# Gate product one tile ahead; the context's short spectrum read from the long one

**Profile.** The page is one execution under the profiler, slowest core; times in us unless marked ns, Lnnn a source line. Parts: engine busy times, 40 slices in busy tenths (PEclk is TensorE's granted clock), DMA queues, the critical chain, the costliest instruction groups (busy, mean ns, idle before and its releaser), DMA issues.

```text
span 669.7 us, 10592 instructions
## 1 busy us (share of the span) xinstructions
PE 617.0 (92%) x3136; PEld 481.9 (72%) x3136; DVE 513.3 (77%) x1414; ACT 299.8 (45%) x505; POOL 176.4 (26%) x215
## 2 busy tenths in 40 slices
PE   5969999999999999999999995899999999997785
PEld 5758888888888888888888874567667667764552
DVE  5788677768767767867776879688998998998476
ACT  5742643553453363364355363444444444432126
POOL 0333101010010010010101023556455455534405
PEclk9989999999999999999999997899999999999889
DMA  9600000001000000110100043433233233220006
GB/s 361 214 0 17 32 1 32 32 1 31 31 0 31 31 2 30 31 31 0 31 31 2 17 143 105 100 95 95 65 94 92 65 87 85 63 62 20 1 0 251
DMA packets 20335, 40.40 MB, mean 60 GB/s; under 512 B 3952, under 2 KB 4848, under 8 KB 20304
## 3 DMA queue, kind: packets, MB, share of 16 engines
q1 hardware_dynamic: 20304, 40.04, 19.8%
HBM read 23.25 MB, written 4.19 MB: 41 GB/s over the span
## 4 chain that ended last, share of the span: by engine, by line
PE 60%; DVE 24%; issue 8%; POOL 4%; ACT 2%; DVEq 1%; DMA 1%; POOLq 0%; ACTq 0%; SPq 0%
PE ps L421 17%; PE ps L423 17%; PE ps L422 17%; DVE spec L1096 4%; PE ps L593 3%; DVE picked L1114 3%; DVE top L1103 2%; DVE tstat L1286 1%; PE ps L722 1%; PE ps L552 1%; DVE shifted L1109 1%; POOL rstd L1532 1%; DVE cross L1089 1%; POOL wgt L1597 1%; DVE x L1067 1%
## 5 line engine op out<-in xcount | busy, mean ns | idle before, releaser
L1358 ACT ACTIVATE side<-mag,search 128x1376 int8<-128x1376 f32 x64 | 92.5, 1445 | 18.6 <-DVE search L887 13.8
L1350 ACT ACTIVATE s<-ps 128x1376 f32<-128x1376 f32 x16 | 21.1, 1321 | 149.0 <-PE ps L423 146.0
L421 PE MATMUL ps<-wdh,sth 128*128 128x512 f32 (+1 forms) x176 | 72.4, 411 | 0.0
L423 PE MATMUL ps<-wdh,stl 128*128 128x512 f32 (+1 forms) x176 | 70.3, 399 | 0.0
L422 PE MATMUL ps<-wdl,sth 128*128 128x512 f32 (+1 forms) x176 | 69.8, 396 | 0.0
L421 PE MATMUL ps<-wuh,xsh 128*128 128x512 f32 (+1 forms) x168 | 64.6, 385 | 0.0
L423 PE MATMUL ps<-wgh,xsl 128*128 128x512 f32 (+1 forms) x168 | 62.1, 370 | 0.0
L422 PE MATMUL ps<-wgl,xsh 128*128 128x512 f32 (+1 forms) x168 | 62.1, 370 | 0.0
L423 PE MATMUL ps<-wuh,xsl 128*128 128x512 f32 (+1 forms) x168 | 62.1, 370 | 0.0
L422 PE MATMUL ps<-wul,xsh 128*128 128x512 f32 (+1 forms) x168 | 62.1, 369 | 0.0
L421 PE MATMUL ps<-wgh,xsh 128*128 128x512 f32 (+1 forms) x168 | 62.1, 369 | 0.0
(11 more groups left out here) (228 smaller groups left out, 1583.2 us busy)
## 6 DMA issues: line engine op xcount, KB each, us to landing
vhat<-vhat SPq DMA_DIRECT2D x32, 256.0 KB, 3.6
x_all<-xT_dram SPq DMA_DIRECT2D x16, 256.0 KB, 2.8
x_all<-x_dram SPq DMA_DIRECT2D x16, 256.0 KB, 2.7
cx<-ctx_in_dram SPq DMA_DIRECT2D x16, 256.0 KB, 2.8
khat<-khat SPq DMA_DIRECT2D x32, 128.0 KB, 2.3
out_dram<-tout SPq DMA_DIRECT2D x16, 256.0 KB, 2.0
x_all<-w_gateT_dram SPq DMA_DIRECT2D x4, 688.0 KB, 6.2
x_all<-w_upT_dram SPq DMA_DIRECT2D x4, 688.0 KB, 6.3
```

Of the source, the lines that this page charges most:

```text
L421: nc.tensor.matmul(out_ap, lhsT=a[0], rhs=b[0], start=start, stop=False)
L423: return nc.tensor.matmul(out_ap, lhsT=a[1], rhs=b[0], start=False, stop=stop)
L1350: nc.scalar.activation(s[:, p], ps_gate[:, 0:I], ACT.Silu).then_inc(silu_done, 1)
L1358: nc.scalar.activation(side[:], mag[:, p], ACT.Sign, bias=thr[:], scale=-1.0, accum_out=balance[:]).then_inc(balanced, 1)
```

**Old kernel.**

| | before |
|---|---|
| time, median of 3 runs | 672.66 us (671.93 to 672.77) |
| time of the profiled execution | 671.48 us |
| its span in the profile | 669.7 us |
| TensorE (PE) busy | 617.0 us, 92% |
| VectorE (DVE) busy | 513.3 us, 77% |
| ScalarE (ACT) busy | 299.8 us, 45% |
| GpSimd (POOL) busy | 176.4 us, 26% |
| mean granted clock of TensorE | 0.98 of full |

**Task.**

```python
# 1: gated product; the smaller half (by size) of each row is set to zero
s = silu(x @ w_gate.T)                 # 1376 wide
s = zero_smallest_half(s)              # per row, top_k(-|s|, 688)
x = layernorm(x + (s * (x @ w_up.T)) @ w_down.T)

# 2: auto-correlation with the context, 8 heads of 64; Q = x, K = V = ctx
corr = ifft(fft(Q) * conj(fft(K))).real          # along 64 rows
w, idx = top_k(corr, 8); w = softmax(w)
out[t] = sum_i w[i] * V[min(idx[i] + t, 63)]
x = layernorm(x + out)

# 3: product with W and b, plus a low-rank term (rank 32) mixed from 8 experts,
#    whose scale needs the maximum over all tiles
x = layernorm(x @ W.T + b + delta)
```

**Modification.**

- First phase: TensorE's iteration n makes the up product of tile n and the gate product of tile n+1, from a second split copy of the input (`xg`, which lies in the tile that holds the transposed sparse values). ScalarE's silu and magnitude move one tile ahead as well, and the steps of the search change places with the copies and splits of the transposed values.
- Second phase: the context's short spectrum is no longer computed. Its values are the even frequencies of the long spectrum, and DMAs gather them; the columns of the transform's matrices are reordered so that they lie right. The long spectrum is made one tile ahead and kept in four slots.
- The second phase's order: TensorE starts with the correlation and then transposes the weights; a part of the FFN product moves to the next iteration. The norm's apply goes from VectorE to ScalarE, with two small GpSimd steps that prepare it; the mask of the weights goes from VectorE to a subtraction on GpSimd.

The core of the diff:

```diff
-            def swap_khat(m):
-
-                sp.wait_ge(khat_copied, m + 1)
-                sp.dma_start(khat[L:P, 1], khat[0:L, 0]).then_inc(khat_swapped, 16)
-                sp.dma_start(khat[0:L, 1], khat[L:P, 0]).then_inc(khat_swapped, 16)
-
-            def swap_vhat(m, p):
+            def gather_khat(m, q):
+
                 sp.wait_ge(vhat_copied, m * 2 + 2)
-                sp.dma_start(vhat[L:P, p, 1], vhat[0:L, p, 0]).then_inc(vhat_swapped[p], 16)
-                sp.dma_start(vhat[0:L, p, 1], vhat[L:P, p, 0]).then_inc(vhat_swapped[p], 16)
-
-            def serve(m, p):
-
-                swap_khat(m)
-                if not isinstance(m, int) or m + 2 < NT:
-                    load_context(m + 2, p)
-                swap_vhat(m, p)
+                wait(sp, crossed, m)
+                for row in range(2):
+                    low_half, high_half = slice(row, L, 2), slice(L + row, P, 2)
+                    sp.dma_start(khat[row:P:2, 0], vhat[row:P:2, q, row]).then_inc(khat_in, 16)
+                    sp.dma_start(khat[high_half, 1], vhat[low_half, q, row]).then_inc(khat_in, 16)
+                    sp.dma_start(khat[low_half, 1], vhat[high_half, q, row]).then_inc(khat_in, 16)
+
+            def swap_vhat(m, q):
+                p = q % 2
+                wait(sp, spec_ready, m * 2 - 2)
+                sp.dma_start(vhat[L:P, PLAIN + p], vhat[0:L, q]).then_inc(vhat_swapped[p], 16)
+                sp.dma_start(vhat[0:L, PLAIN + p], vhat[L:P, q]).then_inc(vhat_swapped[p], 16)
+
+            def serve(m, q):
+
+                gather_khat(m, q)
+                if not isinstance(m, int) or m + 3 < NT:
+                    load_context(m + 3, (q + 1) % 2)
+                swap_vhat(m, q)
...
-                def gate():
-                    if not a:
+                def gate_next(g):
+                    if not a or isinstance(n, int) and n == NT - 1:
                         return
-                    pe.wait_ge(xt_hi, n + 1)
-                    pe.wait_ge(xt_lo, n + 1)
-                    wait(pe, silu_done, n)
-                    if isinstance(n, int) and n == 0:
-                        first_wide(wg, ps_gate, 0, gate_done)
-                    else:
-                        for g in range(NG):
-                            wide(wg, ps_gate, g, gate_done)
+                    if g == 0:
+                        pe.wait_ge(xg_hi, n + 1)
+                        pe.wait_ge(xg_lo, n + 1)
+                        pe.wait_ge(silu_done, n + 1)
+                    wide(xg, wg, ps_gate, g, gate_done)
...
-                gate()
-                if isinstance(n, int) and n == 1:
-                    up(0)
-                    up(1)
-                    up(2)
+                late = isinstance(n, int) and n == 1
+                up(0)
+                if not late:
                     count_far()
+                up(1)
+                up(2)
+                if late:
+                    count_far()
+                gate_next(0)
+                gate_next(1)
+                if not late:
                     turn_sparse(0)
-                else:
-                    count_far()
-                    up(0)
-                    up(1)
+                gate_next(2)
+                if late:
                     turn_sparse(0)
-                    up(2)
                 turn_sparse(1)
                 down(0, 4)
                 turn_sparse(2)
@@ -650,20 +665,18 @@
...
             def spectra(m, p):
 
-                pe.wait_ge(xc_hi, m * 2 + 2)
-                pe.wait_ge(xc_lo, m * 2 + 2)
+                pe.wait_ge(x1s_hi, m + 1)
+                pe.wait_ge(x1s_lo, m + 1)
                 wait(pe, crossed, m)
-                wait(pe, vhat_copied, m * 2 - 1)
-                three(ps_q, [w[:, 0] for w in dfts], [w[:, p] for w in x1s], True, True)
-                three(ps_k, [w[:, 0] for w in dfts], [w[:, p] for w in cs], True, True).then_inc(qk_done, 1)
+                three(ps_q, [w[:, 0] for w in dfts], [w[:, p] for w in x1s], True, True).then_inc(q_done, 1)
 
             def long_spectra(m, p):
 
-                pe.wait_ge(khat_copied, m + 1)
-                if isinstance(m, int) and m < 2:
-                    wait(pe, vhat_copied, m * 2)
-                else:
-                    pe.wait_ge(spec_ready, m * 2 - 3)
+                pe.wait_ge(cs_hi, m + 1)
+                pe.wait_ge(cs_lo, m + 1)
+                wait(pe, vhat_copied, m * 2)
+                if not isinstance(m, int) or m >= 3:
+                    pe.wait_ge(spec_ready, m * 2 - 5)
                 three_rows(ps_v, [w[:, 1] for w in dfts], [w[:, p] for w in cs], v_done)
...
+                if b:
+                    correlation()
                 if c:
                     turn_weights()
                 if c and not b:
                     base(0)
                 if a:
                     spectra(m, p)
-                if b:
-                    correlation()
                 if beside:
                     beside(0)
                     beside(1)
-                if d and b:
+                if d and not (isinstance(m, int) and m == 3):
+                    ffn_h_low()
+                if d:
+                    if not c:
+                        base(3)
                     turn_x2()
                 if c:
                     weight_spectra()
-                if d and not b:
-                    turn_x2()
-                    base(2 if c else 3)
+                    if not b:
+                        base(2)
+                if d and c:
+                    ffn_h_high()
                 if c and not b:
                     delayed_sum()
-                if d and c:
-                    ffn_h_high()
                 if d:
                     ffn_z()
-                if d and c:
-                    ffn_h_low()
-                elif d:
+                if d and not c:
                     pe.wait_ge(spec_ready, NT * 2)
                     ffn_h_part(ps_first8, slice(0, E), h8_done)
-                if a:
-                    long_spectra(m, p)
+                if a and not (isinstance(m, int) and m + 1 >= NT):
+                    long_spectra(m + 1, 1 - p)
                 if d:
                     ffn_d()
                 if c and b:
                     delayed_sum()
 
+            pe.wait_ge(xs_hi, 1)
+            pe.wait_ge(xs_lo, 1)
+            first_wide(wg, ps_gate, 0, gate_done)
...
                 def delay_picks():
-                    for g in range(TOPN):
-
-                        steps.did(nc.vector.match_replace(out=picked[:, g], in_to_replace=top8[:, g],
-                                                          in_values=corr[:, g], imm_value=GONE))
                     dve.wait_ge(exp_done, m * 2 - 1)
                     steps.did(nc.vector.tensor_reduce(den[:], exp8[:], AX_X, ALU.add))
                     steps.settle()
                     steps.did(nc.vector.reciprocal(rden[:], den[:]))
-
-                def delay_weights():
-
-                    flat = [x[:].rearrange("p g t -> p (g t)") for x in (picked, shifted)]
-                    dve.wait_ge(exp_done, m * 2)
-                    steps.settle()
-                    steps.did(nc.vector.scalar_tensor_tensor(flat[0], flat[0], CUT, flat[1], ALU.is_le, ALU.mult))
+                    wait_apart(dve, exp_done, m * 2)
+                    for g in range(TOPN):
+
+                        steps.did(nc.vector.match_replace(out=picked[:, g], in_to_replace=exp8[:, g],
+                                                          in_values=shifted[:, g], imm_value=0.0))
                     steps.end()
+
 
...
                 if d:
                     norm2_stats()
-                if c:
-                    split_weights()
-                if d:
-                    norm2_apply()
                 if b:
                     delay_peaks()
                 if beside:
                     beside(0)
+                if c:
+                    split_weights()
+                if b:
+                    delay_shifts()
                 if d and b:
                     split_x2()
-                if b:
-                    delay_shifts()
                 if c:
                     weight_product(0)
                     weight_product(1)
@@ -1160,8 +1171,6 @@
                     delay_picks()
                 if beside:
                     beside(1)
-                if b:
-                    delay_weights()
                 if a:
                     cross_product()
...
+                def apply_norm2():
+                    act.wait_ge(rstd2_step, (m - 2) * RSTD2_STEPS)
+                    nc.scalar.activation(x2[:], x2[:], ACT.Identity, bias=shift2[:], scale=rstd[:, 1:2]).then_inc(x2_ready, 1)
...
+                    first = (m - 3) * RSTD2_STEPS
+                    nc.gpsimd.tensor_tensor(rstd[:, 0:1], mv[:, 1:2], eps[:], ALU.add).then_inc(rstd2_step, 1)
+                    pool.wait_ge(rstd2_step, first + 1)
```

(107 more changed lines are left out.)

285 lines of the change are left out of this document (145 added, 140 removed).

**Outcome.** New time over old: 1.0762, so slower.

The changed kernel takes 723.54 us (median of 4 runs, 722.81 to 724.18), the kernel before 672.29 us (671.86 to 672.77): 1.0762 times as long, 95% interval 1.0743 to 1.0780. The profiled execution has a span of 721.7 us against 669.7 us.

A forecast was written before the change was run, and what follows sets the result against it. TensorE was taken to set the first phase's pace, TensorE and VectorE, nearly as full, the second's. Fill and drain 3, short spectrum 11 and waits 8 sum to 22 us: 672.7 to about 651 us, 643 to 662 in 8 of 10 cases.

The forecast's parts named there:

- The middle of the first phase: First phase, 100 to 200 us: TensorE busy all 100 us, no product added or removed, so it stays as it is.
- Most of the 9.9 us of waits for the weights: Second phase: correlation ahead of the transposed weights gives these some 1.8 us more; 8 us of TensorE's waits go.
- The three products of the short spectrum: Second phase: removing three products at 0.23 us saves 0.7 us a tile, 11 us over 16 tiles.
- The fill of the first phase: First phase's start: the next tile's gate covers most of TensorE's 4.6 us wait for VectorE's sparse tile.
- the drain: First phase's last iteration: no next gate hides VectorE's search, giving back about 1.5 us; net 3 us with the fill.
- The tail behind the last weights' spectrum: End of the kernel, behind the last tile: keeps its length.
- The gather of the spectrum by DMA: Second phase: runs a tile ahead and should be off the path.
- The strongest way to the other side: GpSimd's longer list delivers weights over 1.5 us later a tile: 24 us more waiting, 676 us; slower overall given 0.05.

**Why the prediction was wrong.**

The kernel was forecast to fall by about 22 us, to 651 us, and rose by 51 us. Main cause: in the first phase the changed order of ScalarE's and VectorE's lists makes the loop of search, copies and splits longer than TensorE's products, and the iteration goes from 24.28 to 26.76 us, 37.2 of the 52.0 us between the two traces. With the copies and splits put back between the steps of the search and the silu behind its last pass, and the gate product still one tile ahead, the kernel took 683.1 us instead of 723.5. The second cause is in the second phase: the correlation's wait for GpSimd's weights. Without it alone the kernel took 706.8 us, and with both mended 667.1 us, which is below the kernel before (0.9909 of it) but still above the forecast range of 643 to 662.

**The middle of the first phase was to stay as it is, as TensorE sets the pace there and the change adds and removes no product.** This step failed, and by itself it turns the sign. Busy for 100 of 100 us says that TensorE is the limit; it doesn't say by how much. VectorE's list is a loop of its own: it ends the search of one tile, starts the next, waits for ScalarE's four passes over the row, splits the transposed blocks, and only then ends the search. In the kernel before VectorE needed 11.60 us from search start to next search end, in an iteration of 23.80 us (202.93 to 226.73); the rest of its list takes 11.62 us in the changed kernel (223.54 to 235.16), where VectorE sets the pace. So its slack was about 0.6 us (23.80 - 11.60 - 11.62); in the neighbouring iteration, of 24.57 us with 12.06 for the first part, the same sum gives 0.9. The change made the first part 14.82 us long, 3.2 us more, and the iteration 26.44 us, which is 2.6 us more: the 3.2 less the slack.

What the 3.2 us are: 1.1 us is a collision. GpSimd's subtraction of 1.29 us begins together with VectorE's last instruction of a search step, which then takes 1.3 instead of 0.22 us, and the step is on the loop. The collision came with the new order: in the kernel before and in the one with the old order put back, the subtraction begins at another place. With the subtraction moved ahead of the search alone, the kernel took 705.5 us, 18.0 less. The other 2.1 us are the late copies and splits: the first copy of a transposed block stands behind three of the four passes and the silu of the next tile ahead of the fourth. With the silu alone put behind the fourth pass the kernel took 717.9 us, 5.6 less. With the first copy and split alone put forward it took 729.4 us, 5.8 more, as ScalarE then stands up to 3.8 us waiting for the transposes with three passes behind it. So no single item of the order is the cause. What brought the iteration back was the whole order of before; which of its parts would be enough was not tested.

A small part of the price is TensorE's clock. In the changed kernel three iterations in the middle took 27.7 us and not 26.4, with 16.04 us from search start to next search end and not 14.82. In one of them TensorE stood still for 2.00 us ahead of the transposes at 244.30, and the products of 512 columns behind them follow each other at 0.43 us, at the lower level of 1.2 GHz, and later at 0.23 us, at 2.4 GHz. The third transposes, and so the last split, come later by that. In the iteration before it the wait was 1.58 us and the granted clock behind it 1.00. After a wait of 1.98 us at 352 us it stayed at 1.00 too. The chain, and then both windows (length, busy us per engine, clock, DMA share, GB/s):

```profile
244.30 0.63 PE ps L606 x4
244.93 0.38 PE ps L427
245.31 0.43 PE ps L428
...
248.81 0.23 PE ps L428
```

```profile
218.00:222.00 4.00, 4.00 (x22) 3.32 (x22) 1.20 (x5) 3.40 (x6) 0.00 (x0) 1.00 0.00 0
244.30:248.30 4.00, 4.00 (x13) 3.23 (x14) 1.19 (x5) 3.23 (x4) 0.00 (x0) 0.57 0.00 0
```

The Trainium skill, page "TensorE: Matmul & The Clock Gate", section "Wait — 56ns, not 53.3ns?", gives 426.7 ns from start to start for 512 columns at the lower clock; the trace agrees, with 0.43 us. At the full clock it gives 215.7 ns; this trace shows 0.23 us, and that is what counts here.

**Most of the 9.9 us of waits for the weights was to go, as the correlation now stands ahead of the transposes and gives the weights 1.8 us more.** This step failed too. The correlation itself waits for the weights of the tile before: it guards the bank that the weights were once made from. By putting the correlation first, the change put the wait first. The loop is then: correlation (2.0 us), VectorE's list from peaks to picks, GpSimd's mask and weights (2.4 us), correlation. The timeline of the changed kernel shows it closed, with 12.8 us from one correlation to the next, as long as a tile took before, though TensorE's own work is shorter:

```profile
548.64 2.02 PE L735 MATMUL ps<-ic,cross 128*128 128x128 f32 x16 [1.35 <-POOL wgt L1654]
...
561.43 0.79 PE L735 MATMUL ps<-ic,cross 128*128 128x128 f32 x5 [1.34 <-POOL wgt L1654]
```

A second way round, over ScalarE's copies and GpSimd's two subtractions for the next inputs, is as long to within 0.1 us: those end at 558.84 us, VectorE's last pick at 558.81, and the mask begins at 558.89. With the mask and weights made ahead of these subtractions the kernel took 726.1 us, so they alone did not hold it.

In the changed kernel VectorE has read that bank for the last time when it has written its shifted copy. With the correlation waiting for that alone the kernel took 706.8 us, 16.7 less, and the wait came up elsewhere only at the start of the phase, 4.2 us at the transposes. It was in the diff to be read: the correlation's `wait(pe, wgt_ready, m - 1)` is an unchanged line of a function whose call the diff moves.

**The three products of the short spectrum were to be worth 0.7 us a tile, 11 us, and the waits 8 us more.** The mechanism shows once nothing hides it: with the copies and splits put back between the steps and the correlation freed of its wait (667.1 us in all, 0.9909 times the kernel before), the weights of successive tiles in the middle of the phase follow each other at 11.5 to 11.6 us, where the kernel before took 12.7 to 12.9 us, and TensorE is busy for 59.99 of 60 us, so the waits are gone. That is about the 1.2 us a tile that the forecast had (11 us over 16 tiles and 8 us over 15 waits). Over the whole phase it was 10.9 us and not 19, so the size was off: the forecast counted 16 steady tiles, but from the first tile's weights' spectrum to the next it took 1.9 us longer than before, and from the last but one to the last 1.6 us longer. Why these two are longer was not tested.

**The fill of the first phase was to gain most of 4.6 us and the drain to give back 1.5, 3 us net.** The sign was wrong. In the changed kernel the first search end comes 3.4 us later than before, and from the last search end to the first weights' spectrum it is 1.4 us longer. TensorE still waits at the first transposes, now 4.1 us for the split and not 4.6 us for the sparse tile. In the kernel with both causes mended, the third search end comes 4.8 us later than in the kernel before (86.45 us against 81.61), and from there to the first weights' spectrum it is as long as before (348.6 us against 348.7). So the fill lost 4.8 us where it was to gain, and the drain cost nothing. The tail behind the last weights' spectrum, which was to keep its length, is 2.1 us longer. None of these was isolated.

**The gather of the spectrum by DMA was to be off the path.** Right: none of TensorE's larger waits ends with it; VectorE waited for it once, 1.48 us, at the start of the second phase.

**The strongest way to the other side was that GpSimd delivers the weights 1.5 us later a tile, 676 us** (651 and 24 us are 675). TensorE did wait for GpSimd's weights, 1.35 us in a steady tile, but GpSimd's longer list was not the reason: with the mask and the weights made ahead of its other work the kernel took 726.1 us, no less than before that edit. And the larger loss, in the first phase, was in no rival.

**What to carry to other kernels.**

A busy engine at 100% is a bound with an unknown margin. Before a list of another engine is reordered, take its own loop from the trace (same operation, one iteration to the next, less its waits) and compare what the edit adds with the slack: here 0.6 to 0.9 us of slack met 3.2 us. When an operation is moved to the front, its waits move with it: read what each guards, and against whom, before counting the time that the move should win. And where a copy frees a bank for the next transposes, look at where it stands among the steps of a serial search: here the copies spread among the steps held the pace, and neither all late nor one early did.

**What the runs showed of the hardware.**

A VectorE instruction on single columns (`scalar_tensor_tensor`, 128x1) took 1.27 to 1.32 us instead of 0.22 us whenever it began together with GpSimd's subtraction of two 128x512 tiles, and ended with it; in two kernels that differ in where the subtraction stands, the long instruction moved with it, and with the subtraction out of the way every step behind the first search took 0.22 us. That gave back 18.0 us of a 723.5 us kernel, 16.3 of them in the 15 iterations, though busy sums hardly show it: the collision itself is 1.1 us in each of 14. A VectorE product of 128x512 with one input in PSUM, which ran for 0.68 us beside the same subtraction (229.57 us, within 229.36 to 230.68), took 0.68 us without it too (231.97 us). The Trainium skill, page "SBUF — State Buffer", section "Summary: rules for kernel authors", says that a VectorE instruction with two SBUF inputs and a GpSimd operation that reads SBUF don't run together, the second to issue waits for the first; the traces agree, with 240.19 us as the start of both and 1.30 and 1.29 us as their lengths.
